# Cross-attention: maxima copied on ScalarE, key differences in PSUM, greatest score by one reduction

### What does this kernel compute?

```python
qp = jnp.einsum('bld,ed->ble', q, Wq)
scores = jnp.einsum('bld,bmd->blm', qp, kv)          # 64 scores per token
idx = jnp.argmax(scores, axis=-1)
mem = jnp.take_along_axis(kv, idx[..., None], axis=1)  # each token's best row
mkv = jnp.einsum('bld,ed->ble', mem, Wkv)
mk, mv = jnp.split(mkv, 2, axis=-1)                  # one 8-column key and value for all heads
logits = jnp.einsum('bhld,bmd->bhlm', qh, mk) * scale
attn = jax.nn.softmax(logits, axis=-1)
out = jnp.einsum('bhlm,bmd->bhld', attn, mv)
```

### What does the change do?

It does four things. The second copy of the head maxima is made by ACT, ahead of its copy of the sums, in place of DVE. The key differences `kdif` lie in columns 320 to 447 of PSUM's bank 0 in place of SBUF. The low key rows are computed straight from them, by one fused operation for each batch, in place of a subtraction from the copy `kcnt` of the sum, which is no longer written there. The greatest score of each token comes from one `tensor_reduce` over the four tiles in place of four `max` (which gave eight values each); the other seven columns of `best` are zeroed once. TensorE's turning of the next group's rows into bank 0 waits for the last key step in place of the fourth.

```diff
+                    pool.memset(best[:], 0.0).then_inc(cx["clear"], 1)
...
+        def kdif_ps(i):
+            return bank[:, in_bank(i), 320:320 + GB * CTX].rearrange("p (b c) -> p b c", b=GB)
...
                     expert_in_act(first_group, 0)
+                n = i - 1
+                if n.real:
+                    act.wait_ge(cx["hmax"], n.done(GT))
+                    act.activation(hmax[:, :, HLOW:HLOW + XH], hmax[:, :, 0:XH], ACT.Copy).then_inc(cx["hmax2"], 1)
                 if (i - 2).real:
                     cross_sums_out(i - 2, 1)
-                n = i - 1
...
             def cross_find(i):
-                dve.wait_ge(x_first, 16)
+                dve.wait_ge(cx["clear"], 1)
                 dve.wait_ge(cx["score"], scored)
-                for t in range(GT):
-                    ins = dve.max(best[:, t, :], score_ps(i)[:, t, :])
-                ins.then_inc(cx["best"], 1)
+                dve.tensor_reduce(best[:, :, 0], score_ps(i), AX.X, ALU.max).then_inc(cx["best"], 1)
...
                 for b in range(GB):
-                    ins = dve.scalar_tensor_tensor(kdif[:, b, :], krep_ps(i)[:, b, :], kbar[:, 0, b:b + 1], used[:, b, :],
+                    ins = dve.scalar_tensor_tensor(kdif_ps(i)[:, b, :], krep_ps(i)[:, b, :], kbar[:, 0, b:b + 1], used[:, b, :],
                                                    ALU.subtract, ALU.mult)
...
-                dve.tensor_tensor(kcnt[:], kdif[:], mean, ALU.add)
-                dve.tensor_tensor(key_parts[:], kdif[:], mean, ALU.add).then_inc(cx["key"], 1)
+                dve.tensor_tensor(key_parts[:], kdif_ps(i), mean, ALU.add).then_inc(cx["key"], 1)
                 dve.wait_ge(cx["key"], i.done(KEY_STEPS, 5))
                 low = slice(2 * QROWS, P)
-                dve.tensor_tensor(key_parts[low], kcnt[low], key_parts[low].bitcast(F32), ALU.subtract).then_inc(cx["key"], 1)
+                for b in range(GB):
+                    ins = dve.scalar_tensor_tensor(key_parts[low, b, :], kdif_ps(i)[low, b, :], kbar[low, 1, b:b + 1],
+                                                   key_parts[low, b, :].bitcast(F32), ALU.add, ALU.subtract)
+                ins.then_inc(cx["key"], 1)
...
-                    dve.wait_ge(cx["hmax"], n1.done(GT))
-                    dve.tensor_copy(hmax[:, :, HLOW:HLOW + XH], hmax[:, :, 0:XH]).then_inc(cx["hmax2"], 1)
...
-                        pe.wait_ge(cx["key"], n1.done(KEY_STEPS, 4))
+                        pe.wait_ge(cx["key"], n1.done(KEY_STEPS))
                     cross_turn_rows(i)
```

More of the change, by code:

```diff
@@ L238, in decoder_kernel @@
         kbar = soon("kbar", [P, 2, GB])
-        kdif = soon("kdif", [P, GB, CTX])
+        soon("space2g", [P, GB, CTX])
         key_parts = soon("key_parts", [P, GB, CTX], F32R)
@@ L389, in decoder_kernel @@
         cx = {n: sem("cx_" + n) for n in (
-            "sum", "raw", "mv", "ve", "cen", "xa", "t", "xat", "qp", "qpt", "ctxg", "keep", "score", "best", "at",
+            "clear", "sum", "raw", "mv", "ve", "cen", "xa", "t", "xat", "qp", "qpt", "ctxg", "keep", "score", "best", "at",
             "hot", "kv", "cnt", "used", "key", "qphi", "qplo", "keys", "vals", "zero", "log", "hmax", "hmax2", "hmaxt",
```

### Where does the old version spend its time?

One profiled execution on the slowest core, in us unless ns is written; L12 is line 12 of the kernel. 1 busy time (PEld: TensorE's weight loads), 2 busy tenths in 40 slices (PEclk: granted clock), 3 DMA queues, 4 the chain that ended last, 5 costly groups with the idle time before them and its releaser, 6 DMA issues.

```text
span 1135.9 us, 22563 instructions
## 1 busy us (share of the span) xinstructions
PE 1067.4 (94%) x7032; PEld 926.7 (82%) x7032; DVE 866.4 (76%) x2622; ACT 684.7 (60%) x1285; POOL 749.9 (66%) x811
## 2 busy tenths in 40 slices
PE   4899999999999999999999878887699999999997
PEld 4799999998999999999998766676478787877875
DVE  3788788877788878877887769897476777777776
ACT  3666666666666666666665645554466566666654
POOL 5788778877788778877886424543166566656664
PEclk8999999999999999999999999999799999999999
DMA  8400010010001000000000112121133333343432
GB/s 241 117 1 1 1 29 2 1 29 3 1 2 29 2 1 13 17 1 2 1 1 2 29 29 57 29 55 29 33 119 114 123 115 122 114 123 105 129 114 75
DMA packets 44587, 57.06 MB, mean 50 GB/s; under 512 B 6904, under 2 KB 21184, under 8 KB 44480
## 3 DMA queue, kind: packets, MB, share of 16 engines
q1 hardware_dynamic: 44480, 55.74, 16.6%
HBM read 46.80 MB, written 2.62 MB: 44 GB/s over the span
## 4 chain that ended last, share of the span: by engine, by line
PE 84%; DVE 8%; ACT 2%; issue 2%; POOL 2%; DMA 1%; SPq 0%; DVEq 0%; POOLq 0%; ACTq 0%
PE bank L1808 15%; PE bank L1632 15%; PE bank L1634 14%; PE bank L1633 14%; PE bank L1627 5%; PE bank L1795 4%; PE bank L1781 4%; PE bank L1829 2%; PE bank L1773 2%; DVE hmax L1418 1%; PE bank L1854 1%; POOL gated L895 1%; PE bank L1703 1%; PE bank L1850 1%; PE bank L1867 1%
## 5 line engine op out<-in xcount | busy, mean ns | idle before, releaser
L895 POOL TENSOR_TENSOR gated<-silu,spread 128x512 f32<-128x512 f32 x128 | 165.0, 1292 | 119.3 <-ACT silu L1150 96.2
L747 POOL TENSOR_TENSOR y_lo<-y,y_hi 128x512 fp32r<-128x512 f32 x96 | 122.5, 1276 | 128.0 <-ACT y_hi L951 128.0
L1808 PE MATMUL bank<-w,hid 128*128 128x128 f32 x1536 | 188.7, 277 | 1.2 <-DVE hid L1211 0.6
L1808 PEld LDWEIGHTS bank<-w,hid 128*128 128x128 f32 x1536 | 180.8, 194 | 2.4 <-DVE hid L1211 1.2
L958 ACT ACTIVATE leaky<-bank 128x512 f32<-128x512 f32 x192 | 114.8, 598 | 97.1 <-PE bank L1634 90.0
L1538 DVE TENSOR_TENSOR eh_lo<-bank,eh_hi 128x512 fp32r<-128x512 f32 x136 | 93.5, 687 | 64.9 <-ACT eh_hi L1140 64.2
L1211 DVE TENSOR_TENSOR hid<-bank,leaky 128x512 f32<-128x512 f32 x192 | 129.9, 680 | 3.6 <-ACT leaky L958 3.1
L1140 ACT ACTIVATE eh_hi<-bank 128x512 fp32r<-128x512 f32 x136 | 81.3, 598 | 70.4 <-DVE bank L1583 68.3
L949 ACT ACTIVATE y<-bank,ln_cols 128x512 f32<-128x512 f32 x96 | 75.2, 783 | 77.0 <-PE bank L1627 75.6
L1632 PE MATMUL bank<-y_hi,w_hi 128*128 128x512 f32 x240 | 103.9, 433 | 8.1 <-POOL y_lo L747 4.3
L1150 ACT ACTIVATE silu<-bank 128x512 f32<-128x512 f32 x136 | 81.1, 596 | 39.9 <-PE bank L1634 38.1
(11 more groups left out here) (261 smaller groups left out, 3026.5 us busy)
## 6 DMA issues: line engine op xcount, KB each, us to landing
spread<-comb_rows SPq DMA_DIRECT2D x256, 128.0 KB, 2.9
q_stack<-qp_hi SPq DMA_DIRECT2D x64, 64.0 KB, 2.0
q_stack<-qp_lo SPq DMA_DIRECT2D x32, 64.0 KB, 2.0
out_x<-final SPq DMA_DIRECT2D x7, 256.0 KB, 3.0
w_in<-in_L_attn_w SPq DMA_DIRECT2D x6, 256.0 KB, 2.6
w<-in_L_attn_w SPq DMA_DIRECT2D x6, 256.0 KB, 3.4
X<-in_x SPq DMA_DIRECT2D x3, 256.0 KB, 4.6
ctx_rows<-in_ctx SPq DMA_DIRECT2D x1, 512.0 KB, 10.9
```

Source lines behind the costliest of these rows:

```text
L747: pool.tensor_tensor(lo[:], y[:], hi[:].bitcast(F32), ALU.subtract).then_inc(s_lo, 1)
L895: pool.tensor_tensor(gated[:, at, :], silu[:, at, :], spread[:, p % SPREADS, :], ALU.mult).then_inc(mx["gated"], 1)
L1808: ins = pe.matmul(res_ps[:, t, :], hid[:, c, t * P:(t + 1) * P], w_2[par(n3)][:, c, :], start=(c == 0), stop=(c == FC - 1))
```

### How fast was the old version?

| what | value |
|---|---|
| time, median of 3 runs | 1138.78 us (1136.21 to 1138.96) |
| profiled execution, its time | 1137.68 us |
| profiled execution, its span | 1135.9 us |
| PE busy | 1067.4 us, 94% |
| DVE busy | 866.4 us, 76% |
| ACT busy | 684.7 us, 60% |
| POOL busy | 749.9 us, 66% |

### Faster or slower?

Change in run time: -0.37%.

The changed kernel took 1131.45 us (median of 20 runs, 1128.80 to 1136.77), the kernel before 1136.48 us beside it (20 runs, 1131.09 to 1139.43). The ratio is 0.9963 with a 95% interval of 0.9951 to 0.9975, which is 4.2 us of 1136.48 us. The two medians lie 5.0 us apart and the two means 4.4 us; single runs of either kernel spread over 8 us, so the text goes by the ratio.

The account below looks back on a forecast made before the run. Cross-attention turns of about 18.5 us were taken as bounded by waits in a VectorE, TensorE, ScalarE loop, more than by any busy engine. Terms 0.8, 1.2, 1.4 and 0.3 sum to 3.7 us: 1135.1 us, range 1131.5 to 1138.8.

Parts of the forecast that it names:

- The reduction gives 0.2 us in an ordinary turn: VectorE's greatest scores, cross-attention: four MAX8 on the path take 0.63 us, one 256-column reduction an estimated 0.4 us.
- The copy by itself gives nothing in an ordinary turn, and 0.2 us more in turns in which it did not hide: VectorE's maxima copy: usually hidden, as VectorE still waited 0.41 us for scores; turns where it did not hide give perhaps 0.4 us.
- Two turns of eight are bound by the keys and gain 0.7 us each: Where logits of the next maxima wait for keys, 0.5 to 1.0 us counts in about two turns; 1.4 us summed.
- The other turns wait the keys' gain away: Key chain ends 1.2 us earlier, but VectorE just waits longer for the projection, where it already waited 1.25 us.
- TensorE's wait for the last key step costs nothing: TensorE's new wait for the sixth key step comes after logits that already need those keys, so no cost.
- ScalarE's copy could hold up the exponentials by 0.5 us a turn: ScalarE's copy, ahead of the sums, delays transposed maxima and exponentials in eight turns: 1142.5 us; chance of slower 0.07.
- The sum of 3.7 us: Whole stage: four ordinary turns 0.8, three others 1.2, two key-bound ones 1.4, ends of the stage 0.3 us.

### Why was the prediction right, and which of its steps were not?

1135.1 us was forecast from 1138.78 us, 3.7 us less; measured were 4.2 us less (ratio 0.9963, interval 0.9951 to 0.9975), and in two more measurements 4.0 and 2.0 us less (0.9965 and 0.9982). As a time the median of 1131.45 us lies 0.05 us under the forecast's range of 1131.5 to 1138.8 us, as the kernel before, too, took 2.3 us less in 20 runs (1136.48 us) than in the three that the forecast started from. Direction and size of the difference hold. The sum came out well in part by luck: what the copy cost where it did not hide was put too low, the two turns taken as bound by the keys (1.4 us forecast, about 0.4 us found) too high, and part of the 4.2 us goes with TensorE's clock, which no term spoke of.

The main cause is VectorE's stretch from the last head maximum to the subtraction of the turned maxima, on which TensorE's logits and all exponentials wait. It lost a copy that GpSimd could hold up, and 0.2 us of four MAX8. In its eight passes the stretch took 19.7 us before and 17.8 us with the change, 1.9 us less. With the copy moved alone the kernel took 1135.07 us beside 1138.48 us (ratio 0.9981), with the reduction alone 1135.67 us (0.9981), with the key part alone 1137.25 us (0.9998, interval 0.9979 to 1.0016). With the copy and the reduction, and the old keys, it took 1135.46 us (0.9982, interval 0.9970 to 0.9994).

A turn is counted below from one subtraction of the turned maxima to the next, which makes seven.

Step by step:

- *The reduction gives 0.2 us in an ordinary turn.* Right. The reduction took 0.43 us (forecast 0.4) for 0.63 us, and with it alone the turns went from 18.35 and 18.44 us to 18.13 and 18.26 us. One turn did not get it: in the whole change the sixth turn took 18.57 us, as before (18.53 us), since VectorE stood idle for 0.46 us between the reduction and the search for the index, in other turns about 0.1 us. The timeline of the changed kernel has it; it was the same in its other two traces. What it waited for is not shown.

```profile
773.83 0.43 DVE L1264 TENSOR_REDUCE best<-bank 128x4 f32<-128x256 f32 x1 [0.86 <-PE bank L1675]
774.72 0.09 DVE L1269 MATCH_VALUE_LOAD best_at<-best,bank 128x8 f32 x1 [0.46 <-DVE best L1264]
```

- *The copy by itself gives nothing in an ordinary turn, and 0.2 us more in turns in which it did not hide.* Right for the ordinary turns, too small for two others. The copy of 128x64 elements took 0.20 us in one turn and 1.28 us in another of the same kernel, and whenever it was long it ended about 0.05 us after an operation of GpSimd that ran beside it. With that GpSimd operation held back until the maxima were found, nothing else changed, the 1.28 us copy took 0.20 us and its turn was 0.37 us shorter. With the copy moved to ScalarE that turn was 0.71 us shorter; 0.35 us of it are this stretch, the other 0.36 us an earlier start of the residual, whose cause is not shown. Ahead of the first subtraction the way from the end of the last head maximum fell from 2.51 to 1.74 us, 0.77 us with the reduction's share in it (with the copy alone 0.34 us, with the reduction alone 0.12 us: the two together give more than their sum there). The lines before and after:

```profile
662.63 0.92 DVE L1453 COPY hmax<-hmax 128x64 f32<-128x64 f32 x1
665.11 0.68 DVE L1459 TENSOR_TENSOR hmax_t<-bank,hmax_t 32x512 fp32r<-32x512 f32 x1
```

```profile
662.12 0.26 ACT L1091 ACTIVATE hmax<-hmax 128x64 f32<-128x64 f32 x1 [0.46 <-DVE hmax L1425]
663.82 0.68 DVE L1463 TENSOR_TENSOR hmax_t<-bank,hmax_t 32x512 fp32r<-32x512 f32 x1
```

  In three more turns the copy was long too (0.91 to 0.94 us), but there the scores came hardly earlier, so nothing was lost. The Trainium skill, page "SBUF — State Buffer", section "Who interferes with whom", states that VectorE's copies in a mode with two ports contend with GpSimd: whichever issues first holds the shared ports for its whole instruction, and the other is blocked. The trace agrees in its numbers, 0.20 us alone and up to 1.28 us beside GpSimd; in which mode the copy ran no row shows.

- *Two turns of eight are bound by the keys and gain 0.7 us each.* This step failed: one turn gained about half of that, the other nothing. The turn taken as key-bound, at 750 us, was long because TensorE's clock was lower there. The eight matmuls of the logits took 1.77 us after a wait of 0.87 us for the keys; in the ordinary turn at 712 us they waited 0.88 us for them, just as long, and took 1.21 us. The view by stretches for the kernel before and then the changed one (stretch, length, busy time of PE, PEld, DVE, ACT, POOL with instructions, granted clock, DMA share, GB/s):

```profile
740.00:760.00 20.00, 17.97 (x133) 14.49 (x132) 17.80 (x65) 10.49 (x21) 9.57 (x12) 0.91 0.16 40
```

```profile
740.00:760.00 20.00, 17.43 (x134) 13.29 (x133) 16.36 (x64) 11.71 (x25) 9.46 (x12) 1.00 0.19 48
```

  The granted clock was 0.91 before (part of the stretch was spent at the lower of its two levels, 1.2 GHz in place of 2.4 GHz) and 1.00 after. With only the copy moved, and the old keys, this turn took 18.44 us at full clock; with only the keys changed it took 18.45 us at full clock, so the keys themselves gave it nothing. In the same stretch VectorE was busy for 17.80 of 20.00 us before: one engine was nearly full there, where the forecast had waits as the bound, more than any busy engine. Where a key chain really came last is the first turn: TensorE waited 3.26 to 3.30 us for the keys in five traces with the old key chain and 2.93 to 2.95 us in four with the new one. At full clock that turn took 17.87 us with the old keys (in the run with GpSimd's operation held back) and 17.51 us with the new ones (key part alone), 0.36 us less, about half of what was forecast for a key-bound turn. The lines of these two:

```profile
672.80 1.21 PE L1704 MATMUL bank<-keys,q_stack 128*128 128x256 f32 x8 [3.30 <-ACT keys L988]
```

```profile
669.93 1.22 PE L1708 MATMUL bank<-keys,q_stack 128*128 128x256 f32 x8 [2.94 <-ACT keys L990]
```

- *The other turns wait the keys' gain away.* Right: the chain is 1.1 us shorter (forecast 1.2), and VectorE's wait for the projection grew from 14.8 to 20.2 us in seven turns.

- *TensorE's wait for the last key step costs nothing.* Right: with only the key part changed, which has this wait, turns 2 to 4, 6 and 7 were those of before within 0.01 us.

- *ScalarE's copy could hold up the exponentials by 0.5 us a turn* (the way to a slower kernel). It did not: it took 0.26 us, and the copy of the sums behind it was over 0.48 us before the turned maxima were there to be taken out. The forecast's price for it was also added up wrongly: 1138.78 us and eight times 0.5 us make 1142.8 us, not 1142.5 us.

- *The sum of 3.7 us* counts four ordinary turns, three others and two key-bound ones, nine turns, where the stage has eight groups, so one turn stands in it twice.

At full clock the traces account for 2.7 us: 0.8 us ahead of the first subtraction, 0.5 us in the first turn (17.87 to 17.34 us), and 1.4 us in the second to seventh (110.72 us, with 18.45 us for the turn at 750 us, less 109.31 us). By cause that is, rounded, 1.9 us for the stretch of the maxima, 0.4 us for the keys in the first turn and 0.5 us for the residual that VectorE starts earlier in two turns. The first measurement's interval reaches down to 2.8 us, those of the others reach below it.

The rest, up to 1.5 us, goes with TensorE's clock, as far as the runs show. Each run's mean granted clock is on record, save for the kernel before in the first measurement. Among the runs with a mean of 0.988 the kernel before took 1135.3 to 1136.33 us (five runs, median 1136.04 us) and the changed one 1131.35 to 1134.54 us (18 runs, median 1133.41 us): 2.6 us apart, close to the 2.7 us of the traces. The kernel before alone goes from 1138.78 us at 0.984 to 1132.01 us at 0.992 (medians of 17 and of three runs). In the measurement with 4.0 us the changed kernel had a clock of 0.9872 on average and the kernel before 0.9854; in the one with 2.0 us these were 0.9869 and 0.9865.

Whether the change itself raises the clock is not shown. In the second to seventh turns the clock fell at the logits in three of five executions with the old key chain and in none of four in which the new chain reached TensorE without delay. A run that made TensorE wait 0.66 us for the keys again and kept all else of the change did not decide it: 0.9991 (0.9975 to 1.0007) beside 0.9982 (0.9967 to 0.9996), with equal second to seventh turns and no fall of the clock in them.

### What carries over to other kernels?

An operation that is long in some turns and short in others, on the same data, is not costed by its mean: look at what runs on the neighbouring engine when it is long, and whether it ends when that ends. Then ask in each turn what comes behind it; only where it came last does moving it pay. Before a matmul that is long after a wait is read as a sign of a critical chain, compare its duration with its own in other turns and read the granted clock: a slower clock can make a turn long in one execution and not in the next.

### What did the runs show of the hardware?

VectorE's operations from SBUF to SBUF were held up by GpSimd far beyond their own length. The copy of the maxima took 0.20 to 1.28 us. At the keys of the kernel before, the sum into `kcnt` (L1322) took 0.69 to 1.05 us and the subtraction from it (L1326) 1.01 to 1.02 us where an operation of GpSimd ran across their start, and both ended about 0.15 us after it. The step between them (L1323) took 0.28 us throughout; in five turns GpSimd's next operation began 0.01 to 0.15 us behind its start. They took 0.29 us each in the last turn, in which GpSimd stood idle. The timeline of the kernel before in that turn:

```profile
784.86 0.29 DVE L1322 TENSOR_TENSOR kcnt<-kdif,kbar 128x128 f32<-128x128 f32 x1
785.07 0.28 DVE L1323 TENSOR_TENSOR key_parts<-kdif,kbar 128x128 fp32r<-128x128 f32 x1
785.38 0.29 DVE L1326 TENSOR_TENSOR key_parts<-kcnt,key_parts 64x128 fp32r<-64x128 f32 x1
```

With one tensor input in PSUM the first of the changed kernel's last key steps (L1327) took 0.29 us in all eight turns; in five of them GpSimd's operation of the kind that had held L1322 (the subtraction in `xsum`) ran from before its start to 0.25 us after its end. That part of the change did what it was built for, 1.1 us an ordinary turn, at a place where in six of seven turns nobody waited.

The granted clock of TensorE over 665 to 680 us was 1.00 in three executions and 0.77 to 0.89 in seven, and the first turn took 17.3 to 17.9 us in the first and 19.2 to 20.2 us in the second kind. With the changed kernel alone it took 17.34 us in one execution and 20.01 us in two others; that swing of 2.7 us, in one turn, stands beside the 4.2 us that the whole change gave.
